# Four constant products of TensorE in front of 49 chosen stages of a macaron block

### What is the reference?

```python
def _layer(x, wqkv, qs, ksc, wo, lg, lb, w1, b1, w2, b2):   # local attention, window 128, 8 heads of 64
    h = shift_token(x)
    q, k, v = jnp.split(h @ wqkv, 3, axis=-1)
    ...
    q = l2norm(q) * qs
    k = l2norm(k) * ksc
    q, k = rotary_xpos(q, k)
    o = local_attention(q, k, v)
    x = x + o @ wo
    h = shift_token(x)
    h = (h - mu) / jnp.sqrt(var + 1e-05) * lg + lb
    a, g = jnp.split(h @ w1 + b1, 2, axis=-1)
    return x + (a * jax.nn.gelu(g, approximate=False)) @ w2 + b2

# x is (4, 1024, 256); _L0_ffn_ref is two such layers, _L0_attn_ref one causal attention of 16 heads of 16
x = x + 0.5 * _L0_ffn_ref(_layernorm(x), ...)
x = x + _L0_attn_ref(_layernorm(x), ...)
x = x + 0.5 * _L0_ffn_ref(_layernorm(x), ...)
```

### What does the change do?

A new function issues bf16 matmuls of the 128x128 identity by the 128x256 band mask into a PSUM bank. Four of them (`times` is 4 everywhere) are put in front of 49 stages: 15 in the first two local layers, 15 in the attention, 19 in the last two. The bank is the one that the stage itself fills next, so the products are overwritten by the stage's first matmul (`start=True`) and nothing reads them. They wait for that bank alone; the stage's waits for its inputs come behind them.

```diff
+def keep_running(eng, c, bank, times):
+
+    for _ in range(times):
+        eng.matmul(bank[:, 0:2 * P], c["ident_bf"][:, :], c["band_bf"][:, :], start=True, stop=True)
...
     KEY_STAGES = ("H", "A1", "AN", "A2", "C")
+
+    extra = {(stage, n, *part): times for times, stage, n, *part in schedule["extra"]}
...
                 for stage, n, *part in plan:
+                    if (stage, n, *part) in extra:
+                        if stage in ("H", "M", "D1", "E2"):
+                            bank = work.fill(eng, (stage, n))
+                        elif stage == "A1":
+                            bank = work.fill(eng, ("qkv", n, projections(n)[0]))
+                        elif stage == "A2":
+                            bank = work.fill(eng, ("qk"[normed(n)[0]], n, 0))
+                        elif stage == "S":
+                            bank = sc.fill(eng, (n, part[0]))[:, 0, :]
...
+                        keep_running(eng, c, bank, extra[stage, n, *part])
                     if stage == "H":
...
     "ffn1": {
+        "extra": [
+            (4, "A1", 0), (4, "A1", 1), (4, "A1", 2), (4, "A1", 3), (4, "A2", 0), (4, "A2", 1),
+            (4, "A2", 2), (4, "A2", 3), (4, "S", 0, 2), (4, "S", 1, 2), (4, "S", 2, 2), (4, "S", 3, 2),
+            (4, "H", 1), (4, "H", 2), (4, "H", 3)],
...
     "attn": {
+        "extra": [
+            (4, "A1", 0, 0), (4, "A1", 0, 1), (4, "A1", 1, 0), (4, "A1", 1, 1), (4, "A1", 2, 0),
+            (4, "A1", 2, 1), (4, "A1", 3, 0), (4, "A1", 3, 1), (4, "A2", 0, 0), (4, "A2", 1, 0),
+            (4, "A2", 2, 0), (4, "A2", 3, 0), (4, "N", 1), (4, "N", 2), (4, "N", 3)],
...
     "ffn2": {
+        "extra": [
+            (4, "A1", 0), (4, "A1", 1), (4, "A1", 2), (4, "A1", 3), (4, "A2", 0), (4, "A2", 1),
+            (4, "A2", 2), (4, "A2", 3), (4, "A1", 6), (4, "A1", 7), (4, "A1", 8), (4, "A2", 6),
+            (4, "A2", 7), (4, "A2", 8), (4, "H", 1), (4, "H", 2), (4, "H", 3), (4, "H", 7), (4, "H", 8)],
...
                 for stage, *which in plan:
                     n, *part = which or [None]
+                    if (stage, *which) in extra:
+                        if stage == "A1":
+                            bank = work.fill(eng, ("qk", n, part[0]))
+                        elif stage == "A2":
+                            bank = work.fill(eng, (transposed_of(n)[0], n, part[0]))
...
+                        else:
+                            bank = work.fill(eng, (stage, *which))
+                        keep_running(eng, c, bank, extra[stage, *which])
```

More of the change, by code:

```diff
@@ L810, in tensor @@
                 for stage, n, *part in plan:
+                    if (stage, n, *part) in extra:
[7 more added lines that the diff above has]
+                            bank = sc.fill(eng, (n, part[0]))[:, 0, :]
+                        elif stage == "D2":
+                            bank = work.fill(eng, ("y", n))
+                        elif stage in ("FA", "FB"):
+                            bank = work.fill(eng, ("g", n, CHUNKS[stage][0]))
+                        else:
+                            bank = work.fill(eng, ("z", n, 0))
+                        keep_running(eng, c, bank, extra[stage, n, *part])
                     if stage == "H":
@@ L1416, in attention_block @@
     KEY_STAGES = ("L1", "L2", "N", "A1", "P", "V", "A2")
+    extra = {(stage, *which): times for times, stage, *which in schedule["extra"]}
     def whole_plan():
@@ L1690, in tensor @@
                     n, *part = which or [None]
+                    if (stage, *which) in extra:
[3 more added lines that the diff above has]
+                            bank = work.fill(eng, (transposed_of(n)[0], n, part[0]))
+                        elif stage == "Y":
+                            bank = work.fill(eng, ("y", n))
+                        else:
+                            bank = work.fill(eng, (stage, *which))
+                        keep_running(eng, c, bank, extra[stage, *which])
                     if stage == "D":
```

### What did one profiled run look like?

One profiled execution on the slowest core, in us unless ns is written; L12 is line 12 of the kernel. 1 busy time (PEld: TensorE's weight loads), 2 busy tenths in 40 slices (PEclk: granted clock), 3 DMA queues, 4 the chain that ended last, 5 costly groups with the idle time before them and its releaser, 6 DMA issues.

```text
span 1163.6 us, 17101 instructions; the slowest of 8 cores (1141.8 to 1163.6 us)
## 1 busy us (share of the span) xinstructions
PE 930.5 (80%) x6022; PEld 788.6 (68%) x6022; DVE 652.0 (56%) x1832; ACT 517.2 (44%) x938; POOL 466.7 (40%) x533
## 2 busy tenths in 40 slices
PE   2368998989898996847788998965689787778996
PEld 1357887878797885837555554544578786667895
DVE  4556755565668662556788774125656324466332
ACT  3234454445555562313355766732335533344442
POOL 2766653555457530254212000045644125754121
PEclk9667787799899997977689998997678868777788
DMA  7200002000110003001000012000101100110000
GB/s 172 90 9 9 17 7 56 8 13 8 36 45 13 2 6 89 5 1 46 1 1 1 1 44 56 1 22 2 43 27 45 41 22 16 30 40 5 4 11 19
DMA packets 51236, 30.96 MB, mean 27 GB/s; under 512 B 30681, under 2 KB 46544, under 8 KB 51152
## 3 DMA queue, kind: packets, MB, share of 16 engines
q1 hardware_dynamic: 51152, 29.87, 9.7%
HBM read 25.73 MB, written 0.66 MB: 23 GB/s over the span
## 4 chain that ended last, share of the span: by engine, by line
PE 62%; DVE 14%; POOL 7%; ACT 6%; issue 5%; DMA 4%; SPq 1%; POOLq 0%; DVEq 0%; ACTq 0%
PE ffn_work_ps L714 10%; PE ffn_work_ps L715 9%; PE ffn_work_ps L716 9%; PE ffn_work_ps L722 6%; PE ffn_o_ps L782 4%; PE ffn_o_ps L780 4%; PE attn_st_ps L1648 4%; PE attn_o_ps L1683 3%; PE attn_s_ps L1665 2%; PE ffn_st_ps L765 2%; PE ffn_st_ps L768 2%; PE ffn_st_ps L767 2%; DMA ffn_staged<-in_L_ffn_wqkv 2%; PE ffn_s_ps L743 2%; DVE attn_s_ps L2000 2%
## 5 line engine op out<-in xcount | busy, mean ns | idle before, releaser
L1228 POOL TENSOR_TENSOR ffn_room<-ffn_room 128x512 f32<-128x512 f32 x53 | 68.2, 1286 | 144.0 <-DVE ffn_room L1094 144.0
L1265 POOL TENSOR_TENSOR ffn_actT_lo<-ffn_act,ffn_actT_hi 128x256 fp32r<-128x256 f32 (+1 forms) x84 | 57.6, 691 | 153.8 <-ACT ffn_actT_hi L1007 153.1
L714 PE MATMUL ffn_work_ps<-ffn_hnT_hi,ffn_w_hi 128*128 128x256 f32 (+1 forms) x336 | 103.8, 310 | 14.0 <-issue 4.7
L722 PE MATMUL ffn_work_ps<-ident,ffn_qk_twice 128*128 128x128 f32 x424 | 75.9, 349 | 41.8 <-POOL ffn_qk_twice L1241 20.6
L958 ACT ACTIVATE ffn_probs<-ffn_st_ps 128x512 f32<-128x512 f32 (+1 forms) x108 | 59.7, 558 | 100.8 <-PE ffn_st_ps L768 100.0
L1241 POOL TENSOR_TENSOR ffn_qk_twice<-ffn_room,ffn_inv 128x1024 f32<-128x1024 f32 x53 | 101.3, 1932 | 2.1
L716 PE MATMUL ffn_work_ps<-ffn_hnT_hi,ffn_w_lo 128*128 128x256 f32 (+1 forms) x336 | 101.4, 303 | 0.0
L715 PE MATMUL ffn_work_ps<-ffn_hnT_lo,ffn_w_hi 128*128 128x256 f32 (+1 forms) x336 | 101.3, 302 | 0.0
L2000 DVE CUSTOM_DVE_ANT_0 attn_s_ps<-attn_s_ps,attn_rough_mask 128x512 f32<-128x512 f32 (+3 forms) x160 | 91.1, 627 | 14.5 <-PE attn_s_ps L1665 14.4
L722 PEld LDWEIGHTS ffn_work_ps<-ident,ffn_qk_twice 128*128 128x128 f32 x424 | 65.9, 182 | 47.4 <-POOL ffn_qk_twice L1241 25.4
L1159 DVE SCALAR_TENSOR_TENSOR ffn_act<-ffn_work_ps,ffn_b,ffn_act 128x256 f32<-128x256 f32 (+1 forms) x84 | 38.6, 463 | 85.6 <-PE ffn_work_ps L716 61.5
(11 more groups left out here) (206 smaller groups left out, 2739.0 us busy)
## 6 DMA issues: line engine op xcount, KB each, us to landing
ffn_staged<-in_L_ffn_wqkv SPq DMA_DIRECT2D x16, 384.0 KB, 4.9
ffn_staged<-in_L_ffn_w SPq DMA_DIRECT2D x16, 341.0 KB, 3.5
ffn_rot<-in_rope_local SPq DMA_DIRECT2D x27, 128.0 KB, 3.7
ffn_x_shift<-x_tile SPq DMA_DIRECT2D x53, 63.5 KB
ffn_staged<-in_L_ffn_wo SPq DMA_DIRECT2D x8, 256.0 KB, 3.9
ffn_staged<-in_L_ffn_w SPq DMA_DIRECT2D x4, 384.0 KB, 3.7
x_tile<-in_L_attn_x SPq DMA_DIRECT2D x8, 128.0 KB, 3.7
ffn_staged<-in_L_ffn_w SPq DMA_DIRECT2D x4, 256.0 KB, 4.1
```

Of the source, the lines that this page charges most:

```text
L714: eng.matmul(out, ahi, bhi, start=(k == 0), stop=False)
L722: last = eng.transpose(bank[0:src.shape[1], m * P:(m + 1) * P], src, c["ident"][:, :])
```

### How fast was the old version?

| | |
|---|---|
| median of 3 runs | 1174.69 us (1174.43 to 1175.54) |
| the profiled execution | 1165.42 us |
| span of its slowest core (core 5) | 1163.6 us |
| spans of the 8 cores | 1141.8 to 1163.6 us |
| mean granted TensorE clock by core | 0.829 to 0.868 |
| busy on core 5: PE, PEld | 930.5 us (80%), 788.6 us (68%) |
| busy on core 5: DVE, ACT, POOL | 652.0 us (56%), 517.2 us (44%), 466.7 us (40%) |
| chain that ended last, by engine | PE 62%, DVE 14%, POOL 7%, ACT 6%, issue 5%, DMA 4% |

### What was expected?

The prediction took latency to bound the kernel at the starts of layers and attention. Added work of +5 to +6 us and a clock gain of -12 us gave about -6.5 us: 1168 us, 1156 to 1179 us eight times in ten.

### Faster or slower?

The kernel now needs 1.2% more time.

The changed kernel took 1189.58 us (median of 25 runs, 1175.84 to 1217.13); the kernel before, run beside it, 1174.36 us (26 runs). The ratio is 1.0125, with a 95% interval of 1.0093 to 1.0158: slower. The profiled execution took 1191.02 us, its slowest core (core 1) 1189.2 us.

A forecast was written before the change was run, and what follows sets the result against it.

The forecast's parts named there:

- Where TensorE is bound: Starts of layers and attention: latency through TensorE, ACT, DVE and POOL; TensorE busy 0.35 us of 4, clock falling to 0.50.
- most of it should fall into idle time: At the 49 places: most of 25 to 42 us of added TensorE time runs while the stage's inputs are being made.
- 10 to 12 groups and 5 to 6 us on the path: Of the 49 places, 10 to 12 put their added products on the path, 0.5 us each: +5 to +6 us.
- 12.7 us of waits for DVE: In the first 80 us, PE waits 12.7 us for DVE's maxima alone, cited as idle time for the added products.
- The gain, 12 us from six tiles at a higher clock: At layer and attention starts, about six of some 19 tiles gain 2 us each from an earlier clock rise: -12 us.
- The way to the other side: Clock still falls in the gap; only added work remains, 0.5 us at some 15 places: 1182 us; slower by over 0.2%: 0.25.

### Why was the prediction wrong?

The forecast was a gain of about 6 us: 1168 us, with a range of 1156 to 1179 us. The kernel took 1189.58 us beside 1174.36 us, and the ratio was 1.0125 (1.0093 to 1.0158).

**The main cause.** The added products are in TensorE's way where it is not waiting. At 28 of the 49 places there was hardly a pause to fill: the products on either side start within 0.8 us of each other in the kernel before, at 23 of them within 0.4 us. There the four products push the next one back, by 17.2 us in sum (mean over the cores). On cores that spent practically no time at the granted clock of 0.81 the whole change left a net cost of 6.5 us per core (1134.4 to about 1141 us, the same in two sets of runs). Doubling the products pushed back 35.1 us and cost 17 us more; products of 16 columns in place of 256 pushed back 4.8 us, won nothing at the clock, and cost 6.1 us. In the traces the growth lies where the groups are: the attention took 186.8 us in place of 183.9, the start of the last local layers 162.2 in place of 158.1 us.

**Where TensorE is bound.** The prediction said that at the starts a tile's chain runs through four engines while TensorE pauses at the low clock. That held: the pause in front of the transposes of core 6 was 9.89 us before, and the clock 0.50 behind it.

**The step that failed: "most of it should fall into idle time", with 10 to 12 groups and 5 to 6 us on the path.** The runs showed 28 groups and 17.2 us pushed back in place of that; on the chain that ended last stood 26 to 32 pieces with 16 to 22 us. The step took the busy share of a stretch for the place of the groups. Its 12.7 us of waits for DVE, which lie at 20 to 100 us and not in the first 80 us as it said, stand in front of the score products, where only four of the groups stand. A group waits for its PSUM bank alone. In front of the stage that transposes q and k back (A2) that lets it run at once, at the beginning of the pause. The stage that multiplies by the projection weights (A1) stands right behind those transposes in TensorE's order, so in front of it there is mostly no pause. With the 19 groups in front of A1 alone the kernel took 1146.22 us for 1139.73 us, with the other 30 alone 1143.45 us.

**The gain, 12 us from six tiles at a higher clock.** Its size was about right. The time at 0.50 fell from 257 to between 225 and 232 us per core, and what was pushed back less what the cores without 0.81 lost is an estimate of what that gave back: 10 to 11 us for the change. The estimate roughly follows the time at 0.50. It is -1.3 us for the 16 columns (4 us more at 0.50), 1.9 us for A1's groups alone (1 us less), 6.2 us for all but those (20 us less) and 11.8 us for eight products (37 us less): about a third of a microsecond for each. The place was half right. The transposes of the second to fourth tile of the first layers took 8.7 us of TensorE in place of 11.5, and 7.7 us in a trace without any time at 0.81; a part of that bought no time, as the second half of a tile's transposes then waits for POOL (0.76 us). The first layers' groups alone cost nothing (0.9994). Behind the long pauses nothing was saved: with 9.01 us of idle time between the four products and the transposes these took 3.80 us (3.48 us before), and with eight products and 8.14 us of idle time 3.82 us. The Trainium skill (TensorE: Matmul & The Clock Gate, Part 1: The HAM clock gate) has the slow clock as the resting state that activity lifts; the trace agrees, 0.50 behind the pause of 9.01 us.

**The way to the other side** was named: the clock falls in the gap all the same and only the added work is left, 1182 us. That is the mechanism at the long pauses, but not at the short ones, where the clock did rise. Its 7.5 us are close to the net cost of 6.5 us by luck: it put the added work on the path at less than half and the gain at nothing.

**The rest of the 15 us is time at the granted clock of 0.81, and its cause is open.** The slowest core of the trace after had 647 us there, that of before 372 us; at 0.07 us for each us (before, two cores with 230 us more of it took 16.4 us longer) this is 19 us of the 26 us between the two profiled executions, and the remaining 7 us fit the 6.5 us of the cores without it. Time at 0.81 varies from run to run and chip to chip: the kernel before took 1174, 1168, 1163, 1150 and 1140 us in five sets of runs. Whether the added activity brings it about is not shown. For it: on one chip the mean time at 0.81, worked out from spans and clocks, was 255 us per core with the attention's groups alone and 213 us with the last layers' alone, against 148 us before; and only the whole change had 0.81 in the attention, on 6 of 24 cores in three traces, against none of 64 in the traces of before and of the seven variants. Against it: in another set of runs on that chip the kernel before itself had 209 us, the whole change 233 us, within their spread, and eight products 120 us. The ratio of the change fell from set to set, 1.0125, 1.0097, 1.0075, but the intervals overlap.

**What stays open besides**: 1.3 us of the 6.1 us that the 16-column products cost. What was pushed back is counted from traces, and no group was tried alone, so what each costs or gives back by itself is not shown.

### What carries over to other kernels?

Filler work for an engine's clock has to be placed by the idle time around it, stage by stage in that engine's order. A group with no pause around it is a delay. One that waits only for its buffer runs at the beginning of a pause: before a pause of 9 us it left the end cold, while at the second to fourth tile of the first layers, where TensorE pauses for 0.2 to 4 us (core 6, before), the transposes ran quicker, and the groups of the first layers together cost nothing. Before adding any, set the slow-clock time that it may save against the delay, place by place; here 20 us less at 0.50 were worth about 6 us and were bought with 11 us of delay. And when the slowest of eight cores is the metric and their clocks differ, compare cores at equal clock states too: the 6 us of the 16-column kernel were invisible in its ratio of 1.0010.

### What did the runs show of the hardware?

A third granted clock, 0.81 (2.4 GHz being 1.00), comes in stretches of up to 144 us and in pairs of cores. At 620 to 660 us of the changed kernel (busy us by engine, then the granted clock, 0.79 and 0.96), core 1 and core 3, of the same die:

```profile
620.00:660.00 40.00, 37.03 (x245) 25.04 (x244) 30.58 (x119) 21.05 (x36) 6.24 (x8) 0.79 0.00 1
```

```profile
620.00:660.00 40.00, 35.01 (x259) 23.32 (x258) 31.23 (x118) 22.95 (x40) 6.26 (x8) 0.96 0.00 1
```

Core 0 goes with core 1, core 2 with core 3. The Trainium skill (TensorE: Matmul & The Clock Gate, Seeing it yourself) describes a peak-current limiter that takes the whole die to 13/16 of the clock once three of its cores run dense matmuls. The value agrees, 0.81; the whole die does not, and on one chip the kernels with the groups in front of A1 only and with all others only, on all eight cores, had none of it in their traces. The measurement decides: here it comes by pairs, and not always. A stretch of the first layers took 214.5 us with it and 207.2 us without, before; the rest of the last layers 248.0 and 234.1 us.
